# Soft experts: the NF4 quantisation of later weights cut into 81 pieces instead of 48

## The diff under test

The three matrices are quantised in 27 pieces each instead of 16: the search for codes works on quarters of a matrix instead of halves, with temporaries of a quarter's length, and the quantisation of the scalers is a piece of its own. In the shared phase a piece follows every one of the 16 additions instead of three in each four. In a unit three pieces stand where there were two and one in turn: behind the first gate, between the second and third residual addition, and behind the second gate. The 72 places of the units outnumber the pieces left, and the last seven stay empty.

```diff
-                    if u == 17:
+                    if u == 15:
                         nf4.sum_scalers(pe, 2)
...
                         dve.tensor_tensor(g.x[:, t, :], psO[:, j % 2, :], g.x[:, t, :], ALU.add).then_inc(taken, 1)
-                        if j < 3:
-                            nf4.quantize(dve, own_nf4, i * 3 + j)
+                        nf4.quantize(dve, own_nf4, t)
...
-                def add_weighted(u):
+                def add_weighted(u, js):
                     e, i = u // NG, u % NG
-                    for j in range(GT):
+                    for j in js:
...
                 for u in range(PARTS):
                     gate(u, 0)
+                    nf4.quantize(dve, own_nf4, NT + u * 3)
                     if u:
-                        add_weighted(u - 1)
-                    nf4.quantize(dve, own_nf4, 12 + u // 2 * 3 + u % 2 * 2)
+                        add_weighted(u - 1, (0, 1))
+                    nf4.quantize(dve, own_nf4, NT + u * 3 + 1)
+                    if u:
+                        add_weighted(u - 1, (2, 3))
                     gate(u, 1)
-                    if u % 2 == 0:
-                        nf4.quantize(dve, own_nf4, 12 + u // 2 * 3 + 1)
-                add_weighted(PARTS - 1)
+                    nf4.quantize(dve, own_nf4, NT + u * 3 + 2)
+                add_weighted(PARTS - 1, range(GT))
...
-        self.step = st.sb("nf4_step", [P, N // 2], BF16)
-        self.above = st.sb("nf4_above", [P, N // 2], BF16)
+        self.step = st.sb("nf4_step", [P, N // 4], BF16)
+        self.above = st.sb("nf4_above", [P, N // 4], BF16)
...
-    PIECES = 16
+    PIECES = 27
...
         n, p = piece // self.PIECES, piece % self.PIECES
+        if n == self.NW:
+            return
...
-        elif p < 14:
-            if p == 9:
-                self.quantize_scalers(dve, own, n)
-            self.find_codes(dve, own, n, (p - 4) // 5, (p - 4) % 5 * 3)
+        elif p == 14:
+            self.quantize_scalers(dve, own, n)
+        elif p < 25:
+            c = p - 4 if p < 14 else p - 5
+            self.find_codes(dve, own, n, c // 5, c % 5 * 3)
...
-    def find_codes(self, dve, own, n, half, first):
-        cut = slice(half * self.N // 2, (half + 1) * self.N // 2)
+    def find_codes(self, dve, own, n, quarter, first):
+        cut = slice(quarter * self.N // 4, (quarter + 1) * self.N // 4)
```

More of the change, by code:

```diff
@@ L2696, in quantize @@
             own.link(dve.tensor_tensor(cut(self.w), cut(self.w), self.spread(self.inv[:])[:, self.half(p - 2), :], ALU.mult))
-        elif p < 14:
-            if p == 9:
-                self.quantize_scalers(dve, own, n)
-            self.find_codes(dve, own, n, (p - 4) // 5, (p - 4) % 5 * 3)
-        else:
-            cut = self.half_of_blocks(p - 14)
-            if p == 14:
+        elif p == 14:
[3 more added lines that the diff above has]
+            self.find_codes(dve, own, n, c // 5, c % 5 * 3)
+        else:
+            cut = self.half_of_blocks(p - 25)
+            if p == 25:
                 dve.wait_ge(self.deqs_in, n * 16 + 16)
-            dve.tensor_tensor(cut(self.value), cut(self.value), self.spread(self.deqs[:])[:, self.half(p - 14), :],
+            dve.tensor_tensor(cut(self.value), cut(self.value), self.spread(self.deqs[:])[:, self.half(p - 25), :],
                               ALU.mult).then_inc(self.value_ready, 1)
@@ L2742, in quantize_scalers @@
         dve.tensor_scalar(deq[:], deq[:], mean[0:GP, :], None, ALU.add).then_inc(self.deq_ready, 1)
-    def find_codes(self, dve, own, n, half, first):
-        cut = slice(half * self.N // 2, (half + 1) * self.N // 2)
+    def find_codes(self, dve, own, n, quarter, first):
+        cut = slice(quarter * self.N // 4, (quarter + 1) * self.N // 4)
         scaled, value, above, step = self.w[:, cut], self.value[:, cut], self.above[:], self.step[:]
-        if half == first == 0:
+        if quarter == first == 0:
             dve.wait_ge(self.value_free, n + 1)
@@ L2761, in find_codes @@
                 out = dve.tensor_tensor(value, value, above, ALU.add)
-                if half == 0:
+                if quarter < 3:
                     own.link(out)
```

## What the kernel has to compute

```python
g = jnp.einsum('td,ndh->tnh', xf, Wgate) + bgate
u = jnp.einsum('td,ndh->tnh', xf, Wup) + bup
h = jax.nn.silu(g) * u
eo = jnp.einsum('tnh,nhd->tnd', h, Wdown) + bdown
routed_out = jnp.einsum('tnd,tn->td', eo, w)
share = jax.nn.silu(xf @ Ws_up + bs_up) @ Ws_down + bs_down
return (routed_out + share).reshape(b, s, d)
```

```python
scalers_1 = jnp.max(jnp.abs(blocks), axis=1)          # blocks of 64
...
scaled = (blocks / scalers_1[:, None]).reshape(-1)
idx = jnp.argmin(jnp.abs(scaled[:, None] - NF4), axis=-1)
...
return jnp.stack([first * rep, second * rep], axis=-1)  # code times its dequantised scaler
```

## Where the time went without the edit

| what | value |
|---|---|
| median of three runs | 5495.07 us |
| profiled execution, its own time | 5484.55 us |
| its span | 5482.5 us |
| PE / DVE / ACT / POOL busy over the span | 75% / 64% / 33% / 25% |
| stretch 2510 to 2631 us (rest of the shared phase) | 121.0 us; PE busy 111.86 (409 matmuls), DVE busy 89.43; granted clock 0.93 |
| stretch 2631 to 2760 us (units) | 129.0 us; PE busy 113.69, DVE busy 81.05; granted clock 0.95 |
| stretch 2760 to 2880 us (units) | 120.0 us; PE busy 88.53, DVE busy 88.83; granted clock 0.87 |
| gate products of the units (L1745) | 48, the first at 2631.0, the last at 3136.0 us |
| adding the shared expert (L1737) | 16, the first at 2511.2, the last at 2630.4 us |
| comparisons on half a matrix (L2758) | 78, 77.6 us busy, 995 ns mean |
| minimum and maximum on half a matrix (L2759) | 36 and 42, 63.6 and 76.3 us busy, 1766 and 1817 ns mean |

### Profiler output for the unedited kernel

One profiled execution on the slowest core, in us unless ns is written; L12 is line 12 of the kernel. 1 busy time (PEld: TensorE's weight loads), 2 busy tenths in 40 slices (PEclk: granted clock), 3 DMA queues, 4 the chain that ended last, 5 costly groups with the idle time before them and its releaser, 6 DMA issues. The chain is left out here.

```text
span 5482.5 us, 51575 instructions
## 1 busy us (share of the span) xinstructions
PE 4097.4 (75%) x15866; PEld 2813.6 (51%) x15866; DVE 3522.4 (64%) x4527; ACT 1817.1 (33%) x3149; POOL 1356.5 (25%) x1383
## 2 busy tenths in 40 slices
PE   5567554999965666558878773188796899999798
PEld 2223243777732222235667533044475688888577
DVE  5999953555555999965675635122286677777632
ACT  3444312444402444322111121011165455555422
POOL 0000014212240000003223104511253666666200
PEclk8888756999987888768989886599998999999899
DMA  2111103555541111100101000199885222222100
GB/s 79 54 58 58 50 34 100 188 188 188 180 126 60 58 58 54 53 9 34 45 12 45 15 18 32 39 272 282 258 305 201 62 78 78 79 78 72 57 1 31
DMA packets 267019, 505.57 MB, mean 92 GB/s; under 512 B 42777, under 2 KB 110105, under 8 KB 261344
## 3 DMA queue, kind: packets, MB, share of 16 engines
q1 hardware_dynamic: 226784, 390.97, 22.1%
q0 software_dynamic: 40064, 112.46, 6.6%
HBM read 401.66 MB, written 101.68 MB: 92 GB/s over the span
## 5 line engine op out<-in xcount | busy, mean ns | idle before, releaser
L605 PE MATMUL m_psY<-m_h,ident 128*128 128x512 f32 x1024 | 586.8, 728 | 405.6 <-DVE m_h L751 405.4
L605 PEld LDWEIGHTS m_psY<-m_h,ident 128*128 128x128 f32 x1024 | 229.0, 234 | 761.8 <-DVE m_h L751 499.3
L769 DVE TENSOR_TENSOR_SCAN m_h<-m_decay,m_h 128x512 f32<-128x512 f32 x512 | 585.6, 1214 | 2.7 <-ACT m_decay L686 2.5
L686 ACT ACTIVATE m_decay<-m_delta,m_A 128x512 f32<-128x512 f32 x512 | 326.7, 710 | 537.6 <-DVE m_h L769 537.4
L751 DVE TENSOR_TENSOR m_h<-m_h,m_bc 128x2048 f32<-128x2048 f32 x128 | 293.7, 2295 | 0.1
L762 DVE TENSOR_TENSOR m_h<-m_du,m_bc 128x2048 f32<-128x2048 f32 x128 | 292.0, 2281 | 1.1 <-DVE m_du L756 1.0
L908 POOL DMA_INDIRECT e_xg<-z_rows,e_idx x128 | 126.5, 989 | 485.6 <-PE e_psT L935 419.6
L427 POOL DMA_INDIRECT slot_token<-n_tok_i,n_slot_i x192 | 188.2, 980 | 198.5 <-DVE n_tok L395 123.2
L1914 PE MATMUL e_psG<-e_z_high,e_wa_high 128*128 128x512 f32 x448 | 181.7, 406 | 68.8 <-POOL e_wa_low L1921 68.8
L2453 DVE TENSOR_REDUCE a_top<-a_psS 128x1 f32<-128x512 f32 x256 | 175.7, 687 | 80.9 <-PE a_psS L1916 80.8
L2387 ACT ACTIVATE a_pT_high<-a_psT 128x512 fp32r<-128x512 f32 x256 | 152.1, 594 | 218.7 <-PE a_psT L2292 218.7
(11 more groups left out here) (398 smaller groups left out, 10700.2 us busy)
## 6 DMA issues: line engine op xcount, KB each, us to landing
m_bc<-m_bc_rows SPq DMA_DIRECT2D x128, 512.0 KB, 3.7
e_wa<-in_L_ffn_w SPq DMA_DIRECT2D x32, 1024.0 KB, 6.0
slot_rows<-e_out SPq DMA_DIRECT2D x32, 1024.0 KB, 4.2
e_wa<-in_L_ffn_w_gate SPq DMA_DIRECT2D x64, 384.0 KB, 4.4
e_wa<-in_L_ffn_w_up SPq DMA_DIRECT2D x64, 384.0 KB, 5.7
e_wb<-in_L_ffn_w_down SPq DMA_DIRECT2D x64, 384.0 KB, 6.8
e_wb<-in_L_ffn_w SPq DMA_DIRECT2D x32, 512.0 KB, 6.3
slot_rows<-e_out SPq DMA_DIRECT2D x64, 256.0 KB, 6.6
```

Source lines behind the costliest of these rows:

```text
L605: last = pe.matmul(psY[:, et, :], g.ident[:], h[:, n % 4, et, :], start=False, stop=(n == NS - 1), skip_group_check=True)
L686: last = act.activation(decay[:, n % 2, et, :], delta[:, et, :], ACT.Exp, scale=A[:, et, n:n + 1])
L769: last = dve.tensor_tensor_scan(h[:, j, et, :], decay[:, n % 2, et, :], h[:, j, et, :], 0.0, ALU.mult, ALU.add)
```

## Forecast, written ahead of the run

TensorE was taken to bound the stage while waiting for VectorE. With 15 to 20 us given back in the shared phase and the units at no change, the sum was about -16 us: 5479 us, range 5445 to 5508.

## Measured

Slower: a run takes 1.0% more time than it did.

The changed kernel takes 5550.32 us (median of four runs, 5547.95 to 5552.08) against 5494.25 us: the ratio is 1.010, 95% interval 1.0082 to 1.0117. It is slower by 56 us, outside the forecast range.

What follows compares the result with a forecast made beforehand.

Steps and rivals of the forecast that it cites:

- I put the units at no change: In the units, sooner weights and a small new stall in nearly all units together: no change, within 20 us either way.
- a loop of gate, piece, addition, two down tiles and two gate blocks: In each unit: 0.95, 4.5, 0.75, 2.7 and 11 us make about 20 us against 16.5, a small stall.
- The piece was put at 4.5 us: A code piece on a quarter, on VectorE: estimated from about 8 us before, with a fixed part near 0.15 us.
- The piece behind the second gate: In the units: the loop of about 20 us counted one piece, 4.5 us, between first gate and additions, and no second.
- The prediction's sentence on the other side: New stall of 4 us or more in 22 units adds to the weight waits: +25 us net, 5520 us; slower 0.19.
- the prediction's step that the weights come sooner: In the units, the second gate no longer behind a long piece: GpSimd reaches weights about 3 us sooner at five experts.
- The shared phase: Four short pieces fit under TensorE's matmuls; 409 matmuls need 93 of the stretch's 121 us: 15 to 20 us given back.
- The added work: On VectorE: twice the code operations, 174 more at some 0.18 us, about 31 us.

## Looking back

### Why the prediction was wrong

The forecast was 5479 us, a gain of 16, from a shared phase that gives back 15 to 20 and units that stay as they were. Measured were 5550, with units 62 us longer and a shared phase 7 us shorter.

**The main cause** is the quantisation piece that the change puts on VectorE between a unit's first gate product and the residual additions. The down products have two PSUM buffers; the third down tile needs the first addition, which now stands behind the piece. TensorE's wait for the additions grew from 31.3 us in 6 waits to 95.7 us in 21, and its matmuls, slower behind these waits, took another 20 us. With only that piece moved behind the first two additions, the same 81 pieces took 5459.9 us, 90 less and 33 less than before the change; with only the place changed in the old kernel, long pieces and all, it took 5616.0, 123 more.

**The step that failed** is "I put the units at no change". The stall itself was seen and located: a loop of gate, piece, addition, two down tiles and two gate blocks (TensorE's gate and up products of 128 channels). It was sized at 20 us and measured 23.8 in a traced unit; over all units it is 24.1 us (567.2 over 23.5), where 21.5 passed before the change. Three terms were wrong:

- The piece was put at 4.5 us; in the traced unit it took 5.4 ahead of the additions and 6.4 behind the second gate. The operations themselves were right (0.52 and 0.89 us on a quarter), but right behind each gate GpSimd makes the low part of its product, and a VectorE operation that meets it takes about 0.95 us longer: 1.47 instead of 0.52, 1.87 instead of 0.89. The 156 comparisons averaged 756 ns. With GpSimd's low parts cut to a quarter of their columns they averaged 621 ns and the kernel took 5514.0 us.
- The piece behind the second gate was taken to hide behind a gate block of TensorE. In the traced unit gate and piece take 7.1 us against 5.5, and in 13 of 23 units the next gate follows this piece without a pause: there it is on the loop too.
- The stall was priced by its idle time alone. After 4.55 us of idleness in the traced unit TensorE's granted clock was 0.50, 1.2 GHz, and the next six matmuls started 0.43 us apart instead of 0.23. From TensorE's restart to the second gate 9.9 us passed, where the loop had 8.2 (two down tiles and a gate block). In the units as a whole TensorE was busy 437.9 us, 417.9 before the change and 416.8 with the piece moved: 20 us.

The sum closes within the trace: waits for the additions +64, TensorE's slower matmuls +20, waits for the weights' and hidden products' low parts -22 (57.8 to 35.8), together the 62 measured in the units. The prediction's sentence on the other side, that the new stall comes on top of the weight waits instead of replacing them, named most of what happened; its 5520 us lacked the long pieces and the slow matmuls. The traces bear out the prediction's step that the weights come sooner (the wait for gate weights from 32.2 to 23.4 us), about 1.8 us at each of five experts where 3 were forecast.

**The shared phase** was mis-sized as well. The forecast took 0.23 us for each of the 409 matmuls left in that phase. The stretches of the kernel before (length, then busy and count of PE, PEld, DVE, ACT and POOL, clock, DMA share, GB/s) and, below, of the changed one:

```profile
2540.00:2570.00 30.00, 28.55 (x110) 20.18 (x110) 20.04 (x16) 5.76 (x9) 6.27 (x4) 0.96 0.00 1
2570.00:2600.00 30.00, 28.43 (x108) 19.92 (x107) 26.99 (x21) 7.57 (x10) 6.83 (x5) 0.96 0.00 1
2600.00:2630.00 30.00, 25.46 (x82) 17.62 (x82) 28.95 (x33) 1.75 (x2) 12.29 (x9) 0.84 0.18 54
```
```profile
2600.00:2630.00 30.00, 30.00 (x113) 21.62 (x112) 23.71 (x39) 4.09 (x5) 12.50 (x11) 0.94 0.17 55
```

TensorE was already busy 95% of the time until 2600 us, with about 109 matmuls in 30 us, 0.28 each: among them are small f32 products of the experts' offsets, 16 in the 60 us from 2540, with a mean of 636 ns where the large ones took 390 to 460. Only in the last 30 us, with 82 matmuls, did VectorE bound, and there the change fills the gap (113). At that pace its 82 matmuls need 23 us, so about 7 us were there to be had, and 7 were gained.

**The added work** was put at 31 us. Doubling the operations at the old places made VectorE busy 31 us more, as forecast, and the kernel 34 us slower; in the changed kernel VectorE was busy 56 us more, and 28 of these went away when GpSimd's low parts were cut to a quarter, so the rest fits the meetings with GpSimd. That the 56 us equal the loss is chance: with the piece moved behind two additions VectorE is busy nearly as long, 3567.9 against 3578.5 us, and the kernel is 90 us faster.

### What to carry to other kernels

Before filler work goes on an in-order engine, ask of each place what stands behind it in the queue, and who waits for that with how many buffers. A small piece ahead of the operation that frees a buffer can cost most of its length in every round (here 90 us in 21 rounds, 4.3 each, for pieces of 5.0 us on average), and more than a large piece behind it; the same pieces one place later made this kernel faster than it had been. And price a filler operation by the company it will have where it is put, not by its mean elsewhere.

### What the runs showed of the hardware

VectorE's penalty for meeting a GpSimd operation was about the same for an operation of 0.52 us and one of 0.89 us (0.95 us each). The loss went by the number of meetings, and that by the place more than by the size. Of the 156 comparisons, minima and maxima on halves before the change, 22 took over 0.3 us more than the uncontended length, 21 us in all; of the 312 on quarters at the same places 28 did, 28 us in all; at the changed kernel's places, right behind the gates, 58 of 312, 57 us in all. With the first piece moved behind two additions 54 still met, and the kernel was the fastest of all measured here, so what a meeting costs depends on who waits for the piece. GpSimd loses too: its low parts of the hidden products have a median of 1.74 us in the changed kernel against 1.29 before.

The Trainium skill, "SBUF — State Buffer", section "Who interferes with whom", says that the two engines share a pair of ports as an exclusive lock, so that one operation blocks until the other is done. The rows of the second half of the unit agree: the comparison that begins at 2859.47, inside GpSimd's low part, ends 0.39 us after that has ended, and the maximum that begins at 2861.01 ends 0.76 us after the next one has, a little under their uncontended 0.52 and 0.89 us.

TensorE's clock fell to half after an idle stretch of 4.55 us between two down tiles of the same unit (0.50 in the stretch behind it, 0.93 in the next). The Trainium skill, "TensorE: Matmul & The Clock Gate", section "HAM oscillation — how this bites in real kernels", describes a kernel whose every round waits long enough to begin cold. This trace shows the like from a PSUM buffer that comes free late: from the first gate product of the units to the last the granted clock was 0.91 before the change, 0.88 after it, and 0.93 with the piece ahead of the additions moved behind two of them.
